# A four-layer graph network on one core: h by ScalarE between layers 0 and 1, slot copies over three engines, a mid-layer block in three pieces

### What is the reference?

```python
h = jnp.maximum(_layernorm(x, axis=-1), 0.0)
x = x + _L0_gnn_ref(h, adj, ...)        # 8 heads, softmax over 2048 x 2048, 64 features
h = jnp.maximum(_layernorm(x, axis=-1), 0.0)
x = x + _L1_gnn_ref(h, adj, w_k, w_q)

def _L1_gnn_ref(h, adj, w_k, w_q):
    h = h - h.mean(axis=-1, keepdims=True)
    h = h / jnp.maximum(jnp.linalg.norm(h, axis=-1, keepdims=True), EPS)
    k = h @ w_k
    q = h @ w_q
    scores = k @ q.T / jnp.sqrt(jnp.float32(EMB))
    a_att = jax.nn.softmax(scores, axis=-1)
    a = adj.astype(jnp.float32) * a_att
    a = a / a.sum(axis=-1, keepdims=True)
    ...
    return result @ h
```

### Which lines change?

VectorE's block at tile 256 becomes three pieces, at tiles 261, 277 and 293. GpSimd's two passes for h go; ScalarE computes h tile by tile as `yr * scale + (-mean * scale)`: four tiles, the square of kq, four tiles, then its half of `q_slot`'s copies, and then the other eight. The second group's squares start ahead of the last turned copy. ScalarE also takes the second half of q's transposes out of PSUM. A projection's small matmul and copy move, and one copy of the variance goes.

```diff
@@ GpSimd
-            pool.wait_ge(s["means"], 1)
-            pool.tensor_tensor(h[:, :, 0:D], yr, bc(y_mean), ALU.subtract).then_inc(s["h_copied"], 1)
+            pool.wait_ge(s["relu_ready"], 1)
             pool.memset(k_slot[:, :, ER:P // 2], 0.0)
-            pool.wait_ge(s["h_copied"], 1)
-            pool.wait_ge(s["scaled"], 1)
-            pool.tensor_tensor(h[:, :, 0:D], h[:, :, 0:D], bc(stat[:, 2, :]), ALU.mult).then_inc(s["h_copied"], 1)
             pool.wait_ge(s["kq_parts"], 1)
@@ VectorE, layer 0
                     dve.memset(h[:, :, D:DA], 1.0)
+                if k == TILES0 // 2 + 5:
                     link(tt(x[:, :, :], x[:, :, :], pb[:, :].unsqueeze(1).to_broadcast([P, NT, D]), ALU.add))
+                if k == TILES0 // 2 + 21:
                     link(dve.reduce_sum(stat[:, 0, :], x[:, :, :], AX.X))
+                if k == TILES0 // 2 + 37:
                     ts(stat[:, 7, :], stat[:, 0, :], 1.0 / D, None, ALU.mult)
                     link(dve.scalar_tensor_tensor(work[:, :, :], bc(stat[:, 0, :]), -1.0 / D, x[:, :, :], ALU.mult, ALU.add))
@@ VectorE, between the layers
-            link(tt(stat[:, 1, :], stat[:, 1, :], stat[:, 3, :], ALU.max))
-            root(stat[:, 2, :], stat[:, 1, :])
-            dve.memset(q_slot[:, :, ER:P // 2], 0.0).then_inc(s["scaled"], 1)
+            tt(stat[:, 4, :], stat[:, 1, :], stat[:, 3, :], ALU.max).then_inc(s["ln_var"], 1)
+            dve.wait_ge(s["ln_var"], 2)
+            dve.memset(q_slot[:, :, ER:P // 2], 0.0)
             dve.wait_ge(s["wa_done"], 2)
-            dve.tensor_copy(w2c[:, D:DX], ps[0:D, 5, 5 * D:5 * D + 2]).then_inc(s["wall_ready"], 1)
+            dve.tensor_copy(w2c[:, D:DX], ps[0:D, 4, 5 * D:5 * D + 2]).then_inc(s["wall_ready"], 1)
+            root_of_four(stat[:, 2, :], stat[:, 4, :])
+            dve.scalar_tensor_tensor(y_mean, y_mean, -1.0, stat[:, 2, :], ALU.mult, ALU.mult).then_inc(s["scaled"], 1)
...
             for n, c in enumerate(Q_PART):
-                q_part = kq_part[:, c, :].rearrange("p (t e) -> p t e", t=NT)[:, :, E:2 * E]
-                dve.tensor_copy(q_slot[:, :, n * E:(n + 1) * E], q_part)
-                r = dve.tensor_copy(q_slot[:, :, P // 2 + n * E:P // 2 + (n + 1) * E], q_part)
+                r = dve.tensor_copy(q_slot[:, :, n * E:(n + 1) * E],
+                                    kq_part[:, c, :].rearrange("p (t e) -> p t e", t=NT)[:, :, E:2 * E])
             r.then_inc(s["q_slots"], 1)
...
-            dve.tensor_copy(qT[0:E2, :].rearrange("p (b n) -> p b n", b=2), psb[0:E2, 0:2, :]).then_inc(s["kq_ready"], 1)
+            dve.tensor_copy(qT[0:E2, 0:TW], psb[0:E2, 0, :]).then_inc(s["kq_ready"], 1)
@@ ScalarE
+            act.wait_ge(s["rows_in"], 2)
+            act.activation(sq1[:, GROUPS[1], :], work[:, GROUPS[1], :], ACT.Square).then_inc(s["squared"], 1)
+            square(sq2, yr, 1)
             turned_out(2, slice(0, HALF // 2), 1)
-            square(sq1, work, 1)
-            square(sq2, yr, 1)
             root(2)
+            act.wait_ge(s["scaled"], 1)
+            for t in range(NT // 4):
+                act.activation(h[:, t, 0:D], yr[:, t, :], ACT.Identity, bias=y_mean[:, t:t + 1], scale=stat[:, 2, t:t + 1])
+            act.wait_ge(s["kqn_done"], 2)
+            act.activation(spare[0][:, 0:KQ], kq, ACT.Square).then_inc(s["squared"], 1)
+            for t in range(NT // 4, NT // 2):
+                act.activation(h[:, t, 0:D], yr[:, t, :], ACT.Identity, bias=y_mean[:, t:t + 1], scale=stat[:, 2, t:t + 1])
+            act.wait_ge(s["kq_parts"], 1)
+            for n, c in enumerate(Q_PART):
+                r = act.activation(q_slot[:, :, P // 2 + n * E:P // 2 + (n + 1) * E],
+                                   kq_part[:, c, :].rearrange("p (t e) -> p t e", t=NT)[:, :, E:2 * E], ACT.Copy)
+            r.then_inc(s["q_slots"], 1)
+            for t in range(NT // 2, NT):
+                r = act.activation(h[:, t, 0:D], yr[:, t, :], ACT.Identity, bias=y_mean[:, t:t + 1], scale=stat[:, 2, t:t + 1])
+            r.then_inc(s["h_copied"], 1)
+            act.wait_ge(s["kq_t"], 1)
+            act.activation(qT[0:E2, TW:N], psb[0:E2, 1, :], ACT.Copy).then_inc(s["qT_ready"], 1)
@@ TensorE
-            pe.matmul(ps[0:D, 5, 5 * D:5 * D + 2], w2T[:, :], a12[:, :], start=True, stop=True).then_inc(s["wa_done"], 1)
             fold_rows(1)
             turn_pairs(1)
+            pe.matmul(ps[0:D, 4, 5 * D:5 * D + 2], w2T[:, :], a12[:, :], start=True, stop=True).then_inc(s["wa_done"], 1)
...
-            pe.wait_ge(s["q_slots"], 1)
+            pe.wait_ge(s["q_slots"], 2)
```

More of the change, by code:

```diff
@@ L221, in gnn_stack @@
             based crossed relus floored selected products denned main_free den_free den_dma den_in rden_ready rden_dma rrow_in0 rrow_in1 normed added
-            last_den last_rows acc_rows out_turned fold_ready x_ready q_slots k_slots kq_parts relu_ready squared means scaled x_back wkq_ready cent_done h_copied kq_ready kqn_done big_ready kq_t big_b big_s
+            last_den last_rows acc_rows out_turned fold_ready x_ready q_slots k_slots kq_parts relu_ready squared rows_in scaled qT_ready x_back wkq_ready cent_done h_copied kq_ready kqn_done big_ready kq_t big_b big_s
             big_bias e_scores e_exp e_masked e_products y_read y_turned y_ready y_products wh_done
@@ L507, in root, with root_of_four @@
                 ts(stat[:, 4, of], var, 1.0, None, ALU.mult).then_inc(s["ln_var"], 1)
+                root_of_four(dst, var, of)
+            def root_of_four(dst, var, of=slice(0, NT)):
                 roots[0] += 1
@@ L699, in add_rows @@
                                                  ALU.mult, ALU.add)
-                link(r)
+                r.then_inc(s["rows_in"], 1)
+                dve.wait_ge(s["rows_in"], n + 1)
                 of = GROUPS[n]
@@ L717, in _ @@
             link(dve.reduce_sum(stat[:, 0, of], yr[:, of, :], AX.X))
-            ts(y_mean, stat[:, 0, :], 1.0 / D, None, ALU.mult).then_inc(s["means"], 1)
-            dve.wait_ge(s["means"], 1)
+            link(ts(y_mean, stat[:, 0, :], 1.0 / D, None, ALU.mult))
             tt(y_prod, y_mean, stat[:, 0, :], ALU.mult)
@@ L725, in _ @@
             link(tt(stat[:, 3, :], stat[:, 3, :], y_prod, ALU.subtract))
-            link(tt(stat[:, 1, :], stat[:, 1, :], stat[:, 3, :], ALU.max))
-            root(stat[:, 2, :], stat[:, 1, :])
-            dve.memset(q_slot[:, :, ER:P // 2], 0.0).then_inc(s["scaled"], 1)
+            tt(stat[:, 4, :], stat[:, 1, :], stat[:, 3, :], ALU.max).then_inc(s["ln_var"], 1)
+            dve.wait_ge(s["ln_var"], 2)
+            dve.memset(q_slot[:, :, ER:P // 2], 0.0)
             dve.wait_ge(s["wa_done"], 2)
-            dve.tensor_copy(w2c[:, D:DX], ps[0:D, 5, 5 * D:5 * D + 2]).then_inc(s["wall_ready"], 1)
+            dve.tensor_copy(w2c[:, D:DX], ps[0:D, 4, 5 * D:5 * D + 2]).then_inc(s["wall_ready"], 1)
+            root_of_four(stat[:, 2, :], stat[:, 4, :])
+            dve.scalar_tensor_tensor(y_mean, y_mean, -1.0, stat[:, 2, :], ALU.mult, ALU.mult).then_inc(s["scaled"], 1)
             dve.wait_ge(s["kqn_done"], 1)
-            link(tt(kq.rearrange("p (u w e) -> p w u e", w=2, e=2 * E),
+            (tt(kq.rearrange("p (u w e) -> p w u e", w=2, e=2 * E),
                     ps[:, 6:8, 0:KQ // 2].rearrange("p w (u e) -> p w u e", e=2 * E),
-                    stat[:, 2, :].rearrange("p (u w) -> p w u", w=2).unsqueeze(3).to_broadcast([P, 2, NT // 2, 2 * E]), ALU.mult))
+                    stat[:, 2, :].rearrange("p (u w) -> p w u", w=2).unsqueeze(3).to_broadcast([P, 2, NT // 2, 2 * E]), ALU.mult)
+                .then_inc(s["kqn_done"], 1))
+            dve.wait_ge(s["kqn_done"], 2)
             link(dve.tensor_copy(kq_part[:, 0, :], kq))
@@ L742, in _ @@
             for n, c in enumerate(Q_PART):
-                q_part = kq_part[:, c, :].rearrange("p (t e) -> p t e", t=NT)[:, :, E:2 * E]
-                dve.tensor_copy(q_slot[:, :, n * E:(n + 1) * E], q_part)
-                r = dve.tensor_copy(q_slot[:, :, P // 2 + n * E:P // 2 + (n + 1) * E], q_part)
+                r = dve.tensor_copy(q_slot[:, :, n * E:(n + 1) * E],
+                                    kq_part[:, c, :].rearrange("p (t e) -> p t e", t=NT)[:, :, E:2 * E])
             r.then_inc(s["q_slots"], 1)
-            link(tt(kq_rem, kq, kq, ALU.mult))
-            link(dve.reduce_sum(stat[:, 0:2, :].rearrange("p a t -> p (a t)"), kq_rem.rearrange("p (m e) -> p m e", e=E), AX.X))
+            dve.wait_ge(s["squared"], 5)
+            link(dve.reduce_sum(stat[:, 0:2, :].rearrange("p a t -> p (a t)"), spare[0][:, 0:KQ].rearrange("p (m e) -> p m e", e=E), AX.X))
             dve.reduce_max(small[:, 0:2], stat[:, 0:2, :].rearrange("p a t -> p (a t)").rearrange("p (t w) -> p w t", w=2),
@@ L1467, in _ @@
                     (jt, b), p2 = TILES1[k], k % 2
+                    if jt == HB:
+                        pe.wait_ge(s["qT_ready"], 1)
                     if k >= 2:
@@ L1478, in _ @@
```

(2 more changed lines are left out.)

### Where does the old version spend its time?

One profiled execution on the slowest core, in us unless ns is written; L12 is line 12 of the kernel. 1 busy time (PEld: TensorE's weight loads), 2 busy tenths in 40 slices (PEclk: granted clock), 3 DMA queues, 4 the chain that ended last, 5 costly groups with the idle time before them and its releaser, 6 DMA issues.

```text
span 976.0 us, 18032 instructions
## 1 busy us (share of the span) xinstructions
PE 883.8 (91%) x7000; PEld 329.1 (34%) x7000; DVE 713.9 (73%) x1178; ACT 548.4 (56%) x964; POOL 535.9 (55%) x662
## 2 busy tenths in 40 slices
PE   6899999999998999999999679899979849999981
PEld 5733222222222222222222522233343334555550
DVE  3655557888888887887878679421559668999996
ACT  2689666666665666666656258100130138878863
POOL 3267659889896898988887110000000007778751
PEclk9679999999998999999999879999979967999995
DMA  8671111111210202111000000000000000000000
GB/s 170 150 140 35 55 59 40 30 70 34 74 39 21 73 27 75 40 60 42 27 14 24 1 1 1 1 1 2 1 0 1 1 0 0 1 1 1 1 1 21
DMA packets 23035, 32.64 MB, mean 33 GB/s; under 512 B 14587, under 2 KB 14715, under 8 KB 21926
## 3 DMA queue, kind: packets, MB, share of 16 engines
q1 hardware_dynamic: 20646, 23.11, 7.8%
q0 software_dynamic: 2304, 8.39, 4.7%
HBM read 38.58 MB, written 1.29 MB: 41 GB/s over the span
## 4 chain that ended last, share of the span: by engine, by line
PE 74%; DVE 18%; issue 4%; ACT 3%; SPq 0%; DMA 0%; POOL 0%; DVEq 0%; ACTq 0%
PE ps L1354 23%; PE ps L1364 11%; PE ps L1536 9%; PE ps L1341 6%; DVE big L501 5%; PE ps L1333 4%; PE ps L1484 3%; PE ps L1574 3%; PE ps L1210 2%; DVE big L885 2%; DVE big L498 2%; PE ps L1618 2%; PE ps L1582 1%; PE ps L1321 1%; DVE big L635 1%
## 5 line engine op out<-in xcount | busy, mean ns | idle before, releaser
L635 DVE COPY_PREDICATED big<-mask,ps 128x512 f32<-128x512 uint8 x512 | 341.3, 729 | 114.8 <-PE ps L1341 110.3
L445 POOL TENSOR_SCALAR big<-big 128x512 f32<-128x512 f32 x512 | 355.5, 711 | 79.0 <-PE ps L1364 77.8
L1064 ACT ACTIVATE ps<-ps 128x512 f32<-128x512 f32 x512 | 268.7, 584 | 144.5 <-PE ps L1333 144.2
L1354 PE MATMUL ps<-big 128*32 128x512 f32 x2048 | 254.7, 602 | 0.0
L475 POOL TENSOR_TENSOR big<-big 128x512 f32<-128x512 f32 x34 | 56.0, 1648 | 263.6 <-ACT big L1151 263.6
L1364 PE MATMUL ps<-big 128*32 128x512 f32 x1024 | 135.4, 601 | 0.0
L1333 PE MATMUL ps<-op_r,op_l 18*128 18x512 bf16 x512 | 112.2, 386 | 6.2 <-DVE big L635 4.5
L1354 PEld LDWEIGHTS ps<-big 128*32 128x32 f32 x2048 | 53.7, 109 | 119.6 <-issue 110.5
L1341 PE MATMUL ps<-op_r,op_l 9*128 9x512 bf16 x512 | 75.0, 389 | 0.4 <-ACT ps L1064 0.2
L1618 PE MATMUL ps<-big 66*128 66x512 f32 (+3 forms) x160 | 69.1, 562 | 3.5 <-DVE big L885 2.2
L501 DVE TENSOR_TENSOR big<-big,mask 128x1024 f32<-128x1024 f32 (+4 forms) x72 | 66.9, 956 | 5.7 <-ACT big L1092 4.2
(11 more groups left out here) (293 smaller groups left out, 1088.5 us busy)
## 6 DMA issues: line engine op xcount, KB each, us to landing
big<-max_scratch SPq DMA_DIRECT2D x8, 1024.0 KB, 4.8
big<-rden_scratch SPq DMA_DIRECT2D x30, 256.0 KB, 3.3
big<-in_adj_dram POOLq DMA_DIRECT2D x12, 512.0 KB, 9.2
op_l<-split_scratch SPq DMA_DIRECT2D x56, 36.0 KB
op_r<-split_scratch SPq DMA_DIRECT2D x56, 36.0 KB
work<-in_adj_dram POOLq DMA_DIRECT2D x2, 512.0 KB, 12.6
h_nat<-in_adj_dram POOLq DMA_DIRECT2D x2, 512.0 KB, 11.9
x_nat<-in_x_dram SPq DMA_DIRECT2D x1, 512.0 KB, 4.9
```

The lines of the kernel that those rows point to most:

```text
L445: pool.tensor_scalar(ring[:, k % RING, :], vrow[:, head % 2, i0:i0 + HALF], HUGE, g0[:, head, jt:jt + 1], ALU.min, ALU.max).then_inc(s["ba ...
L635: dve.copy_predicated(ring[:, k % RING, :], mask[:, jt, i0:i0 + HALF], ps[:, slot("tile", k), :])\
L1064: act.activation(ps[:, at_slot, :], ps[:, at_slot, :], ACT.Relu, scale=-1.0).then_inc(s["relus"], 1)
L1354: m = pe.matmul(ps[32 * w:32 * (w + 1), MAIN, :], vp[:, head, jt + w // 2, 32 * (w % 2):32 * (w % 2 + 1)], ring[:, (u + w // 2) % RING, :] ...
```

### What were the times without the change?

| what | value |
|---|---|
| median of 3 runs | 978.97 us (977.32 to 979.09) |
| profiled execution, time | 977.81 us |
| profiled execution, span | 976.0 us |
| TensorE busy | 883.8 us, 91% |
| VectorE busy | 713.9 us, 73% |
| ScalarE busy | 548.4 us, 56% |
| GpSimd busy | 535.9 us, 55% |
| chain that ended last | TensorE 74%, VectorE 18%, issue 4%, ScalarE 3% |

### What did the forecast say?

The prediction took VectorE, with TensorE waiting, to bound the two places changed: mid layer 0 and the path to layer 1. It summed 978.97 - 5.0 - 3.8 = 970.2 us, range 966.8 to 974.0.

### Faster or slower?

The kernel needs nearly the same time, 0.46% less.

The changed kernel takes 975.02 us (median of 22 runs, 968.86 to 978.81), the kernel before 978.93 us (median of 22). The ratio is 0.9954, with a 95% interval of 0.9941 to 0.9968: by that ratio 4.5 us less (the two medians differ by 3.9), half of the 8.8 us forecast and outside the range given.

What follows compares the result with a forecast made beforehand.

Steps and rivals of the forecast that it cites:

- the path from layer 0 to layer 1: Between layers 0 and 1, where VectorE holds up TensorE: terms not all adding up, counted as 3.8 us less.
- The split of VectorE's block at tile 256: Middle of layer 0: VectorE's four operations in a row, split into three pieces sixteen tiles apart, give 5 us back.
- largest term: Between layers 0 and 1: without GpSimd's passes over h, VectorE's slowed statistic and cast return about 2.4 us.
- earlier squares: Between layers 0 and 1: starting squares earlier gives 0.4 us.
- shared slot copies: Between layers 0 and 1: twelve slot copies, 2.1 us on VectorE, take about 1.4 us when shared with ScalarE.
- a halved copy: Between layers 0 and 1: halving the copy of q's transposes (1.21 us) gives 0.5 us.
- The cost of the block before: Middle of layer 0: TensorE idles 2.86 us, then loses 2.75 us at half clock, about 5.6 us in all.
- each is shorter than the 2.6 us that TensorE ran on by itself. I expect 5 us back.: Middle of layer 0: pieces of 1.7, 1.2 and 1.8 us, sixteen tiles apart, return 5 us of the block's 5.6.
- The strongest rival of the prediction: Layer 0: each piece idles TensorE 0.6 us, then half clock, 9.9 us; path returns only 1.9; 981.4 us; slower 0.03.

### Why was the prediction wrong by half?

**The main cause of the measured outcome** is the path from layer 0 to layer 1. With that part of the change alone the kernel took 974.44 us against 977.28, 3.0 us less (interval 1.6 to 4.4), and the whole change earned 4.5 us. The split of VectorE's block at tile 256, forecast at 5 us, measured 0.7 us by itself (interval from 2.0 us faster to 0.7 slower).

**The path: right in its largest term, and 0.4 us short in sum.** The prediction counted 3.8 us from the removal of GpSimd's two passes, from earlier squares, from shared slot copies and a halved copy. From the last select of layer 0 to the first exponential of layer 1 the trace shows 3.4 us less. The largest term was read rightly: the statistic that took 1.07 us took 0.18, the cast that took 1.82 took 0.29, together 2.4 us, once GpSimd no longer ran beside them. The trace before shows the mechanism: both ended about 0.15 us after GpSimd's pass ended (555.13 against 554.97, 559.85 against 559.70). The Trainium skill, on the page "SBUF — State Buffer", section "SBUF: two separate sides", says that VectorE and GpSimd share a pair of ports as an exclusive lock, held for a whole instruction, which a VectorE instruction contends for in a 2-port mode or, against a GpSimd instruction that reads SBUF, with two inputs there. The trace agrees, with the two ends above; and not every VectorE instruction was held up, as a reduction ran inside the first of GpSimd's passes, from 553.07 to 554.97 us, in its usual 0.42 us:

```profile
553.61 0.42 DVE L722 TENSOR_REDUCE stat<-big 128x4 f32<-128x256 f32 x1 [0.42 <-ACT big L1050]
```

The small h tiles took 0.36 us each on ScalarE, and its slot copies, behind eight of them, began 0.12 us after VectorE's, so those eight cost next to nothing. The last eight (2.65 us) stand in the chain that ended last, ahead of ScalarE's half of q's transposes; the 0.4 us that are missing may have gone there, which no run shows.

**The cost of the block before: somewhat low.** It was put at 5.6 us, 2.86 of idle TensorE and 2.75 of half clock. The lead of a trace, here and below, is how much earlier than in the trace before the same instruction starts, both counted from the select of tile 250. In a kernel with only this block changed, into twelve pieces at every eighth tile, the lead was already 6.3 us at tile 264, so the block cost at least that. In the changed kernel it was 5.5 us there, behind the first piece, and 4.9 at tile 270.

**The step that failed** is "each is shorter than the 2.6 us that TensorE ran on by itself. I expect 5 us back." It priced the new pieces at almost nothing. The 2.6 us were one measurement at one place; behind the start of the first new piece TensorE ran on for only 1.2 us, behind that of the third for 1.7. VectorE had three selects (1.99 us) in every 2.4 us just ahead of the old block, so it had 0.4 us to spare in each such round, and a piece falls between selects that TensorE waits for. At the first piece TensorE idled 0.92 us, at the third 0.88 us in one wait. In lead, the first piece cost about 1.6 us (4.9 us at tile 270, against 6.4 with the twelve pieces and the rest of the change), the second nothing (4.9 us on either side of it), the third 1.7 us in two traces. In three other traces of kernels with the three pieces TensorE's clock fell to half there as well, and the third piece cost 3.3 us. Layer 0 thus ended 3.2 us earlier at best and 1.4 at worst, not 5. Smaller pieces did not mend that: the block in twelve pieces, most of 0.4 us, kept 3.1 us of layer 0 by itself. Why it keeps no more is not shown; that VectorE must do the same work out of little slack is the likely reason.

**What happened to the rest.** The sum had no term for what follows layer 0: it took a gain there to reach the end. In the trace of the change the lead was 7.3 us at the start of layer 3 and 3.0 at its tile 10. Nothing there was edited; TensorE fell to half clock at 799.4 us, 1.7 us behind an idle gap of 1.3 us, and stayed there for 27.3 us, where before it fell at 813.0 for 13.7. With the split alone the stretch was 23.9 us and the lead fell from 5.1 to 2.4 us; with the path alone or the twelve pieces the stretch was 13.7 us and the lead held. So in these traces the lead was lost where the clock stayed down longer; that the three-piece split brings this about by where in time it puts the rest of the kernel is argued, not shown. The twelve pieces, which kept no more of layer 0, made the kernel 3.4 us faster instead of 0.7, and with the rest of the change 6.8 instead of 4.5; that their lead met no longer stretch may be luck.

Whether this is why the time of the split alone shows only 0.7 us is not settled. Matmuls added to keep TensorE's clock up at the start of layer 3 did so in the kernel before; with the split they left 6.8 us at half clock there, in its trace a lead of 1.2 us at the start of layer 3 became 3.0 us behind at the end, and it measured 0.12% slower (well inside the interval); its third piece had cost 3.3 us. And part of the gap lies ahead of the edit: in the trace of the split alone tile 250 began 1.65 us later than before, so that 2.4 us of lead from there on show as 0.7 us between the two traced executions (977.07 and 977.81 us). Whether its other runs began as late no trace shows. The strongest rival of the prediction, that every piece lets TensorE fall to half clock, came true for one piece in three traces, at 1.6 us above the plain stall.

### What carries over to other kernels?

A piece of work is not free because it is shorter than the time that the engine behind it once ran on: on an engine with 0.4 us to spare in 2.4 us, three pieces of 1.2 to 1.8 us cost 1.6 us, nothing and 1.7 us of lead at three places, and twelve of mostly 0.4 us cost about as much in all. Measure the slack where the piece is to go. When a gain is shown in its own stage, follow the lead from stage to stage against the trace before, since a stall or a clock that falls elsewhere can take it back in a layer that nobody edited. And where VectorE runs slow with no wait in sight, look at what GpSimd runs in the same microseconds.

### What did the runs show of the hardware?

Matmuls whose result nobody reads made the kernel before 0.71% faster (971.17 us, ratio 0.9929) where they filled TensorE's idle time through the opening of layer 3: the granted clock stayed at 1.00 instead of 13.7 us at 0.50. With the split or the whole change in the kernel the same matmuls left 6.8 us at half clock there. Sixty of them only ahead of layer 3 earned nothing (ratio 1.0001): the clock fell 2.1 us behind an idle gap of 1.31 us and stayed down for 23.9 us. TensorE was busy for 2.00 of 2.00 us while it was at half clock in layer 3 (800 to 826 us after the change), so a full busy row does not show that the clock is up.

The start of a run moves by itself: the select of tile 250 lay between 2.7 us earlier and 2.1 us later than before in traces of kernels that are the same up to there, and the 22 runs of the kernel before and of the changed kernel spread over 7 and 10 us. A difference between two single traces must be counted from a point ahead of the edit.
